# Value matmuls of two attention steps issued back to back, with four probability buffers instead of three

### What is the reference?

```python
scores = jnp.einsum('bqhd,bkhd->bhqk', q, k)
scores = jnp.where(causal_mask[None, None], scores, NEG)
attn = jax.nn.softmax(scores, axis=-1)
out = jnp.einsum('bhqk,bkhd->bqhd', attn, v).reshape(b, s, HIDDEN)
...
logits = jnp.einsum('bhqd,bhkd->bhqk', q, k_ctx) / math.sqrt(dk)
...
probs = jax.nn.softmax(logits, axis=-1)
out = jnp.einsum('bhqk,bhkd->bhqd', probs, v_ctx)
```

### What was edited?

At steps of odd k, TensorE now issues the value matmuls of steps k-3 and k-2 one behind the other; at even k it issues none. The third of a step in which they stand, behind the two pairs of scores, is unchanged. `prob` gets a fourth buffer, and ScalarE copies bank 0 out one step later, at k = 2 and k = 6 instead of 1 and 5. The matmuls themselves, their number and their operands stay.

```diff
 PV_LAG = 2
-RING = 3
+PV_STEPS = 2
+RING = 4
 assert NSTEP % RING == 0
 
 
-COPY_AT = {PV_LAG - 1: 1, KT + PV_LAG - 1: 0}
+COPY_AT = {PV_LAG: 1, KT + PV_LAG: 0}
 TURN_AT = {PV_LAG + 2: 1, KT + PV_LAG + 2: 0}
@@
                     for part in range(3):
                         if part < 2:
                             scores(L, unit, slot, k, part)
-                        elif k >= PV_LAG:
-                            values(L, unit, k - PV_LAG)
-                        elif not first:
-                            values(L, unit - 1, NSTEP + k - PV_LAG)
+                        elif k % PV_STEPS == PV_STEPS - 1:
+                            for behind in range(k - PV_LAG - PV_STEPS + 1, k - PV_LAG + 1):
+                                if behind >= 0:
+                                    values(L, unit, behind)
+                                elif not first:
+                                    values(L, unit - 1, NSTEP + behind)
```

### What does the profiler show before the change?

The page is one execution under the profiler, slowest core; times in us unless marked ns, Lnnn a source line. Parts: engine busy times, 40 slices in busy tenths (PEclk is TensorE's granted clock), DMA queues, the critical chain, the costliest instruction groups (busy, mean ns, idle before and its releaser), DMA issues.

```text
span 1085.0 us, 18444 instructions
## 1 busy us (share of the span) xinstructions
PE 943.3 (87%) x5581; PEld 482.1 (44%) x5596; DVE 830.3 (77%) x1684; ACT 446.0 (41%) x642; POOL 370.5 (34%) x481
## 2 busy tenths in 40 slices
PE   6995999989999897898894799999999967879685
PEld 6562344434444443554462244444444443526254
DVE  5899888878885466536489988888888458886974
ACT  1330466656666442211222066666666632222220
POOL 5144122211222116356246112222111115664853
PEclk9996799999999898999997589999999988989997
DMA  7149533344400321000016221110010000000001
GB/s 276 39 101 187 84 44 46 42 51 60 60 2 2 98 111 39 0 1 1 0 37 135 48 38 38 38 31 22 24 37 1 2 1 1 1 20 1 19 2 39
DMA packets 43603, 48.26 MB, mean 44 GB/s; under 512 B 8080, under 2 KB 37904, under 8 KB 43280
## 3 DMA queue, kind: packets, MB, share of 16 engines
q1 hardware_dynamic: 43536, 47.35, 20.5%
HBM read 34.61 MB, written 12.32 MB: 43 GB/s over the span
## 4 chain that ended last, share of the span: by engine, by line
PE 25%; DVE 14%; issue 8%; POOL 4%; ACT 1%; DVEq 0%; POOLq 0%; ACTq 0%
PE ps L610 5%; PE ps L592 5%; PE ps L576 5%; DVE mraw L1058 4%; PE ps L718 2%; POOL qs_a L1465 1%; POOL qs_a L1455 1%; PE ps L679 1%; PE ps L656 1%; PE ps L581 1%; PE ps L510 1%; PE ps L525 1%; PE ps L713 1%; DVE shared L1025 1%; DVE shared L1300 1%
## 5 line engine op out<-in xcount | busy, mean ns | idle before, releaser
L1058 DVE TENSOR_REDUCE mraw<-ps 128x1 f32<-128x512 f32 (+3 forms) x608 | 369.0, 653 | 37.3 <-PE ps L581 19.8
L867 ACT ACTIVATE shared<-ps 128x1024 f32<-128x1024 f32 (+3 forms) x384 | 297.2, 811 | 177.8 <-PE ps L592 175.6
L576 PE MATMUL ps<-ks_a,qs_a 96*128 96x512 bf16 (+3 forms) x768 | 231.1, 350 | 35.0 <-DMA ks_a<-k_parts 20.9
L1376 POOL TENSOR_SCALAR_AFFINE_SELECT shared<-shared 128x256 f32<-128x256 f32 x256 | 102.8, 407 | 434.1 <-ACT shared L867 430.8
L592 PE MATMUL ps<-qs_a,ks_a 99*128 99x512 bf16 (+3 forms) x768 | 181.6, 330 | 4.3 <-issue 3.0
L610 PE MATMUL ps<-shared,vbuf 128*32 128x512 f32 (+3 forms) x1536 | 163.7, 499 | 0.4 <-POOL shared L1376 0.4
L576 PEld LDWEIGHTS ps<-ks_a,qs_a 96*128 96x128 bf16 x768 | 71.2, 100 | 194.8 <-DVE mraw L1058 122.2
L679 PE MATMUL ps<-qs_a,gu 128*128 128x512 bf16 x374 | 92.5, 404 | 26.6 <-DVE shared L1300 20.0
L675 PE MATMUL ps<-hT,qs_a 128*128 128x512 f32 x192 | 93.0, 635 | 12.7 <-DVE shared L1248 12.5
L592 PEld LDWEIGHTS ps<-qs_a,ks_a 99*128 99x128 bf16 x768 | 61.1, 98 | 70.0 <-ACT shared L867 41.2
L581 PE MATMUL ps<-causal,identb 128*128 128x128 bf16 x512 | 92.0, 232 | 0.0
(11 more groups left out here) (150 smaller groups left out, 1218.2 us busy)
## 6 DMA issues: line engine op xcount, KB each, us to landing
qs_a<-q_parts SPq DMA_DIRECT2D x96, 128.0 KB, 3.8
ks_a<-k_parts SPq DMA_DIRECT2D x48, 128.0 KB, 5.6
q_parts<-shared SPq DMA_DIRECT2D x16, 192.0 KB, 3.2
q_parts<-attn_a SPq DMA_DIRECT2D x16, 192.0 KB, 3.2
xres<-in_x SPq DMA_DIRECT2D x4, 512.0 KB, 13.5
ks_a<-in_guT SPq DMA_DIRECT2D x1, 2048.0 KB, 13.0
out<-xres SPq DMA_DIRECT2D x4, 512.0 KB, 2.9
attn_a<-in_wmod SPq DMA_DIRECT2D x1, 1536.0 KB, 7.4
```

Of the source, the lines that this page charges most:

```text
L576: mm = pe.matmul(ps[:, bank, n * j:n * (j + 1)], qs[0:M_ROW, slot, half, h, P * q:P * (q + 1)], ks[0:M_ROW, slot, 0 if L else h, at:at + n ...
L867: act.activation(prob[:, k % RING, 2 * pair:2 * pair + 2, 0:TILE - off], ps[:, 4 + 2 * pair:6 + 2 * pair, 0:TILE - off], ACT.Exp).then_inc ...
L1058: dve.tensor_reduce(mraw[:, int(kind == "tail"), heads[0]:heads[-1] + 1, half * KT + q], ps[:, bank, 0:m * len(heads)].rearrange("p (h k) ...
L1376: pool.affine_select(out=v, in_=v, compare_op=ALU.is_ge, fill=0.0, base=0, pattern=[[0, 2], [1, P]], channel_multiplier=-1).then_inc(s["dg ...
```

### What were the times without the change?

| what | before |
|---|---|
| device time, median of three | 1085.72 us (1081.91 to 1085.98) |
| span of the profiled execution | 1085.0 us |
| TensorE matmul busy | 943.3 us, 87% |
| VectorE busy | 830.3 us, 77% |
| ScalarE busy | 446.0 us, 41% |
| GpSimd busy | 370.5 us, 34% |
| mean granted TensorE clock | 0.929 |
| value matmuls (L610), busy | 163.7 us, 1536 instructions |
| transposed scores (L592), busy | 181.6 us, 768 instructions |
| scores for the maxima (L576), busy | 231.1 us, 768 instructions |
| row maxima on VectorE (L1058), busy | 369.0 us, 608 instructions |
| exponentials on ScalarE (L867), busy | 297.2 us, 384 instructions |

### Faster or slower?

New time over old: 1.0335, so slower.

The kernel with the change takes 1120.56 us (median of four, 1118.83 to 1121.92) beside 1084.14 us for the kernel before (median of four). The ratio is 1.0335, 95% interval 1.0311 to 1.0359: 3.4% slower, 36 us. The profiled execution has a span of 1118.7 us, with a mean granted clock of 0.933 beside 0.929, so the clock is not the reason.

What follows compares the result with a forecast made beforehand. The prediction took TensorE to bound the attention stages. A gain of 17 us from fewer switches, less about 6 us of returning waits and zero for the fourth buffer, took 1085.7 minus 11 to 1075 us, range 1062 to 1089.

Steps and rivals of the forecast that it cites:

- TensorE sets the pace in attention: Inside a layer's attention, TensorE was said to be the limit, busy 29.35 of 30 us, VectorE next at 26.04.
- merging saves 10 to 23 us of switches: At value matmuls, 96 merges were to save 0.10 to 0.24 us each by halving switches between weight shapes.
- the fourth buffer counts for nothing: The fourth probability buffer in attention was put at zero, since TensorE hardly waits on buffers.
- about 6 us come back as waits: Between double groups TensorE was to outrun VectorE and wait for a score bank, returning about 6 us of 17.
- the 88 waits: Waits in one layer for the same releaser as TensorE's 0.41 us bank wait, taken as mostly hidden.
- the slower outcome would cost 0.3 us a pair, to 1097 us: TensorE waits 0.3 us more per pair for VectorE or ScalarE, 29 us against 17 saved; slower had chance 0.16.

### Why was the prediction wrong?

**The main cause.** A layer's attention is eight units of twelve steps each, and the change moved all value matmuls into every second step. They are work that TensorE does without giving anything to VectorE or to ScalarE before the next scores; spread one group to a step, they gave these two engines the time to catch up. Bunched, they leave VectorE idle for 1.10 us at the end of a double group, and then comes a step in which TensorE fills the three score banks faster than they are emptied. A unit of attention takes 33.06 instead of 30.87 us at full clock, 16 times, which is 35 of the 36 us. TensorE's added waits are 3.48 us a unit, less 1.28 us of saved switches, and 2.70 of the 3.48 stand in the steps that lost their value matmuls.

What it waits for there is shown in part. With each row maximum taken over half its keys, in both kernels, the pairing cost 1.27 us a unit instead of 2.19; with the exponentials halved as well, 0.84 us. So about 0.9 us lie with the pace of the reductions and about 0.4 us with that of the exponentials, in this order of the cuts. The larger share of the added waits, 2.13 of 3.48 us, stays with both cuts, in four of the twelve steps, three of them without value matmuls. There the trace names VectorE's short chains of dividing and negating and the narrowest exponentials; that share was read, not isolated by a run.

**That TensorE sets the pace in attention: right on the row, too simple as a reading.** It was busy for 29.35 of 30 us. But with the reductions cut from 0.653 to 0.406 us each, the unchanged schedule went from 1083.59 to 1052.67 us: VectorE, busy 26 of those 30 us, was a second limit close behind. Measured from start to start of its matmuls, TensorE waited 2.13 us in each unit of the kernel before, and 1.55 us of that went with the shorter reductions. Being 98% busy meant that the schedule interleaved well, not that TensorE could be sped up alone.

**That merging saves 10 to 23 us of switches: right.** Two groups of 512 columns took 1.00 us each from first start to the next matmul, the double group 1.86 us (728.24 to 730.10). With the entries the saving is 1.28 us a unit, 16 times about 20 us, and the value matmuls' busy time fell by 163.7 - 143.3 = 20.4 us. The Trainium skill, page "TensorEngine Tiling (Array Packing)", section Key Properties, says that changing the tiling mode drains TensorE; the trace agrees in that each switch costs time, about 0.15 us for a group's fixed part and 0.09 us for its entry, though it does not show that this time is a drain.

**That the fourth buffer counts for nothing: right.** The kernel before with four probability buffers and nothing else gave a ratio of 1.0023, with an interval that includes 1.

**That about 6 us come back as waits: this is the step that failed.** They were 3.48 us a unit, some 56 us. The kind of wait was named: VectorE can just run dry in a double group, and between double groups TensorE outruns it and waits for a bank, while two exponentials nearly fill a step. Its size was not worked out; the 6 us are a bare guess, and they are nine times too small. VectorE did run dry (1.10 us idle), but 2.70 of the 3.48 us stand in the steps without value matmuls. The rows for this were at hand. TensorE already waited 0.41 us in one place for a bank, and in one layer 81 weight loads waited 44.4 us and 7 matmuls 2.9 us for VectorE (together the 88 waits and 47.3 us of the forecast). These waits were taken as mostly hidden, when they were the sign that VectorE was level with TensorE and that the value groups stood between. That TensorE also waits behind the division and the negation was no term of the forecast.

**That the slower outcome would cost 0.3 us a pair, to 1097 us: right in kind, too small.** The waits grew by 3.48 / 6 = 0.58 us a pair.

**What the length of the group had to do with it.** Putting the two groups of an odd step apart, so that none was longer than 1.06 us, did not help: 1133.87 us, 4.5% above the kernel before, with the same waits of 0.88 and 0.97 us in the fifth and the ninth step of a unit, which have no value matmuls. The waits in the steps that kept them did fall, from 1.77 to 0.29 us a unit, but the steps without them waited 4.15 us beside 3.85, and the switches came back. It is the empty steps that cost, more than the long burst. Nor was it the place of the division alone: with the division of the outputs moved into the steps of the double groups the kernel took 1118.09 us, 2.9% above the kernel before, and the waits went to the neighbouring steps. That ScalarE's copy of the outputs moved one step later with the pairing was not run by itself; in both kernels TensorE waits for that copy only twice, 1.6 us in all.

**How to read the busy share here.** TensorE's busy time fell by only 3.6 us, though the value matmuls alone lost 20.4 us, and its busy share of a unit looks healthy, 30.09 of 33.06 us. The busy times overlap and run on into short waits: at 733.56 a matmul starts 0.37 us after the one at 733.19, whose 128 columns need 0.06 us, and no idle time is shown. The Trainium skill, page "Perfetto Trace Analysis", section Tensor Engine Instruction, says that the end of a matmul is estimated by the profiler; starts compared with starts gave the account above, the busy column did not.

### What carries over to other kernels?

Work that fed no other engine was a spacer here. Before bunching such work, take the steps that lose it and compare, for each of the other engines, the work that such a step hands over with the step's new length. Where a second engine is nearly as busy as TensorE, as VectorE was here with 26.04 of 30 us beside 29.35, and weight loads wait for it where matmuls seem not to, do not count on a gain before that engine's work in each step is laid against the step's new length. Judge such a change by the period of one steady unit at full granted clock, and by starts of matmuls, since here the busy time hid waits of a few tenths of a microsecond behind the modelled ends of the matmuls.

### What did the runs show of the hardware that was not expected?

Halving the elements of a reduction does not halve it: the medians over all forms are 0.678 us in the changed kernel and 0.415 us with half the keys. Read as a straight line that leaves, as an estimate, about 0.415 - (0.678 - 0.415) = 0.15 us fixed in each.

One stop of TensorE took its clock with it. With row maxima and exponentials both halved and the value matmuls unpaired, TensorE stood still once in the second layer; windows of that stretch (start and end, length, then busy us of TensorE, weight loads, VectorE, ScalarE and GpSimd, the granted clock, the DMA share and GB/s):

```profile
716.00:718.00 2.00, 2.00 (x19) 0.59 (x21) 1.25 (x5) 1.01 (x4) 0.95 (x3) 1.00 0.03 8
718.00:722.00 4.00, 0.52 (x8) 0.00 (x0) 1.30 (x5) 0.07 (x1) 0.77 (x2) 0.85 0.04 6
722.00:724.00 2.00, 1.74 (x11) 1.19 (x12) 0.00 (x0) 0.59 (x1) 0.00 (x0) 0.50 0.06 10
724.00:726.00 2.00, 2.00 (x12) 1.20 (x9) 0.85 (x2) 0.33 (x2) 0.41 (x1) 0.50 0.00 0
...
728.00:730.00 2.00, 2.00 (x22) 1.17 (x20) 1.28 (x5) 1.43 (x3) 0.81 (x2) 1.00 0.00 0
```

TensorE was idle for about 3.5 of the 4 us, and after it the granted clock was 0.50, the 1.2 GHz level, until some time between 726 and 728 us; then it was back at 2.4 GHz. The unit took 6.3 us more than its neighbours, enough to hide half of a difference of 0.84 us in each of 16 units.

The profile names no releaser for the stop, but one row of its page sets this run apart. The queue that carries instructions moved 53 packets, where the kernel before and all the other runs have 44. First the kernel before, then this run:

```profile
q8 instruction: 44, 0.72, 0.3%
```

```profile
q8 instruction: 53, 0.87, 0.4%
```

In the trace three of these packets start at 717.8, 718.7 and 722.8 us, around the stop. The kernel before has a stop of 3.0 us of the same kind in its first layer, at 240 us, with packets at 240.4 and 243.5 us. That TensorE waited for its own code is thus likely, but no run shows it.
